# One of sixteen u·B products per sequence moved to GpSimd, and two scans exchanged, in a four-layer state-space stage

**Profile.** The page is one execution under the profiler, slowest core; times in us unless marked ns, Lnnn a source line. Parts: engine busy times, 40 slices in busy tenths (PEclk is TensorE's granted clock), DMA queues, the critical chain, the costliest instruction groups (busy, mean ns, idle before and its releaser), DMA issues.

```text
span 2401.2 us, 36107 instructions
## 1 busy us (share of the span) xinstructions
PE 2173.5 (91%) x13420; PEld 1162.4 (48%) x13420; DVE 1944.3 (81%) x2251; ACT 1358.1 (57%) x2972; POOL 1434.0 (60%) x714
## 2 busy tenths in 40 slices
PE   8999989999988888888888888888887899999999
PEld 5666654575533333333333333333332466666457
DVE  5666657647699999999999999999999466665674
ACT  4554443434566766767667676666764454554433
POOL 2343322212489988889898898889887143333130
PEclk9999999999999999999999999999998899999999
DMA  3000001000100000000000000000000000000000
GB/s 130 1 1 1 1 5 52 1 1 1 73 31 1 1 4 5 14 1 1 3 5 14 1 1 4 5 3 1 1 10 5 1 1 1 1 1 1 0 1 18
DMA packets 9403, 24.17 MB, mean 10 GB/s; under 512 B 1361, under 2 KB 5809, under 8 KB 8209
## 3 DMA queue, kind: packets, MB, share of 16 engines
q1 hardware_dynamic: 9232, 21.87, 2.6%
HBM read 20.82 MB, written 1.05 MB: 9 GB/s over the span
## 4 chain that ended last, share of the span: by engine, by line
PE 48%; DVE 30%; issue 18%; ACT 2%; POOL 1%; DMA 0%; DVEq 0%; POOLq 0%
DVE ps L1255 14%; DVE arena L1260 8%; PE ps L347 6%; PE ps L364 6%; PE ps L388 5%; PE ps L375 5%; PE ps L632 4%; PE ps L1012 3%; PE ps L944 2%; PE ps L395 2%; PE ps L352 2%; PE ps L607 2%; DVE arena L701 2%; PE ps L595 2%; DVE arena L703 2%
## 5 line engine op out<-in xcount | busy, mean ns | idle before, releaser
L1368 POOL TENSOR_TENSOR arena<-arena 128x1280 f32<-128x1280 f32 x256 | 757.5, 2964 | 119.5 <-DVE arena L1260 119.5
L1260 DVE TENSOR_TENSOR_SCAN arena<-arena,ps 128x640 f32<-128x640 f32 x512 | 761.3, 1487 | 17.7
L1012 PE MATMUL ps<-arena,rep 32*128 32x320 f32 x2048 | 420.9, 487 | 152.2 <-DVE arena L1260 139.3
L1183 ACT ACTIVATE arena<-ps 128x638 f32<-128x638 f32 x512 | 358.5, 700 | 299.1 <-PE ps L1004 286.9
L556 POOL TENSOR_TENSOR arena<-arena 128x1024 f32<-128x1024 f32 x128 | 242.3, 1893 | 426.9 <-DVE arena L491 426.9
L1004 PE MATMUL ps<-arena,rate 32*128 32x320 f32 x2048 | 420.8, 487 | 0.0
L1255 DVE TENSOR_TENSOR ps<-ps,arena 128x640 f32<-128x640 f32 x512 | 415.0, 811 | 4.9 <-PE ps L1012 4.6
L450 ACT ACTIVATE arena<-ps,arena 128x256 f32<-128x256 f32 x512 | 235.5, 472 | 270.7 <-DVE arena L485 270.7
L267 DVE COPY arena<-ps 128x512 f32<-128x512 f32 x432 | 285.8, 685 | 116.8 <-PE ps L388 73.2
L1012 PEld LDWEIGHTS ps<-arena,rep 32*128 32x128 f32 x2048 | 156.6, 185 | 418.9 <-DVE arena L1260 336.0
L264 ACT ACTIVATE arena<-ps 128x512 f32<-128x512 f32 (+2 forms) x384 | 203.1, 530 | 224.2 <-PE ps L612 72.9
(11 more groups left out here) (167 smaller groups left out, 3374.8 us busy)
## 6 DMA issues: line engine op xcount, KB each, us to landing
bq<-in_bq SPq DMA_DIRECT2D x5, 1024.0 KB, 7.2
bo<-in_bo SPq DMA_DIRECT2D x3, 1024.0 KB, 13.4
m<-in_mtaps SPq DMA_DIRECT2D x4, 512.0 KB, 6.4
resid<-in_x SPq DMA_DIRECT2D x4, 256.0 KB, 4.2
wk<-in_wk SPq DMA_DIRECT2D x2, 512.0 KB, 4.2
wv<-in_wv SPq DMA_DIRECT2D x2, 512.0 KB, 7.2
wo<-in_wo SPq DMA_DIRECT2D x2, 512.0 KB, 8.1
wf<-in_wf SPq DMA_DIRECT2D x2, 512.0 KB, 9.2
```

The lines of the kernel that those rows point to most:

```text
L1012: mm = nc.tensor.matmul(ps_u(n, k), rep[rows, q * 8:q * 8 + 8, :].rearrange("p e n -> p (e n)"), B["u"][rows, p, i, :], start=True, stop=True)
L1183: nc.scalar.activation(B["da"][:, n % DEEP, :, 1:SEQ], ps_dt_pair[:, :, 1:SEQ], ACT.Exp).then_inc(s["da"], 1)
L1260: nc.vector.tensor_tensor_scan(whole(B["h"], n % HDEEP), whole(B["da"], n % DEEP), ps_dbu(n), 0.0, ALU.mult, ALU.add).then_inc(s["h"], 1)
L1368: nc.gpsimd.tensor_tensor(both, both, B["csb"][:, p:p + 1, :].to_broadcast([P, 4, SEQ]), ALU.mult).then_inc(s["hc"], 2)
```

**Starting point.**

| what | us |
|---|---|
| median of 3 runs (lowest, highest) | 2402.15 (2397.84, 2402.24) |
| the profiled execution, its own time | 2402.89 |
| its span | 2401.2 |
| VectorE busy, whole span | 1944.3 (81%) |
| VectorE busy in 780 to 1200 us | 412.88 of 420 |
| GpSimd busy in 780 to 1200 us | 379.32 of 420 |
| ScalarE busy in 780 to 1200 us | 287.20 of 420 |
| mean of one 128 x 640 GpSimd product (line 1330) | 1.543 |

**Reference program.**

```python
dA  = exp(dt[..., None] * A)                    # per channel and state
dBu = dt[..., None] * Bm[:, :, None, :] * xi[..., None]
h   = dA[t] * h + dBu[t]                        # scan over the 320 positions
y   = sum over states of h * C[t]  + xi * D
```

**Modification.** In each sequence the product of u and B of step 2 (`APART`) is no longer VectorE's. ScalarE copies the spread u of step 2 from PSUM into an SBUF tile, GpSimd multiplies the tile by B in place, and the scan of step 2 reads it there. VectorE now takes the steps in the order 0, 1, 3, 2, 4, ... The counts that ScalarE, VectorE and TensorE wait for are fitted to that order; `burst(4)` also waits for the copy.

```diff
@@ -39,6 +39,7 @@
 DEEP, HDEEP = 4, 8
 FRONT_LEAD = 3
 FOLD_SLOT = 6
+APART = 2
 SPLIT = STATES - FRONT_LEAD
 WBANKS = 4
 Y_AT = 6 * 2 * SEQ + 4 * 2 * 2 * SEQ
@@ -854,6 +855,7 @@
             for n in ("sq", "xw", "x96"):
                 B[n] = a.take(SEQ)
             B["hn"] = a.take(CONV - 1 + SEQ)
+            B["apart"] = m1[:].rearrange("p h c -> p (h c)")[:, CONV * 2 * P + 2 * P:CONV * 2 * P + 2 * P + 2 * SEQ]
             B["pe"] = whole(B["ex"])[:, 0:BATCH * CTX]
             B["pl"] = whole(B["ez"])[:, 0:BATCH * CTX]
             assert a.at == FRONT_END
@@ -1021,6 +1023,8 @@
                 k = g * STATES + n
                 if n == 0:
                     pe.wait_ge(s["u"], g + 1)
+                if n == APART + 2:
+                    pe.wait_ge(s["ucopy"], g + 1)
                 pe.wait_ge(s["h"], k + 3)
                 more = n + 1 < STATES or ahead is not None
                 if more:
@@ -1179,7 +1183,7 @@
             def decay(n, k):
 
                 act.wait_ge(s["dtfull"], k + 1)
-                act.wait_ge(s["h"], k + 1)
+                act.wait_ge(s["h"], k + (2 if n == APART + DEEP else 1))
                 nc.scalar.activation(B["da"][:, n % DEEP, :, 1:SEQ], ps_dt_pair[:, :, 1:SEQ], ACT.Exp).then_inc(s["da"], 1)
 
             def add(g, slot):
@@ -1189,6 +1193,9 @@
 
             def states(lo, hi, g, l, p, before, after, ahead):
                 for n in range(lo, hi):
+                    if g is not None and n == APART:
+                        act.wait_ge(s["ufull"], g * STATES + n + 1)
+                        act_copy(B["apart"].rearrange("p (k t) -> p k t", k=2), ps_u_pair(n)).then_inc(s["ucopy"], 1)
                     if g is not None and (n + 1 < STATES or after is not None):
                         decay((n + 1) % STATES, g * STATES + (n + 1))
                     if before is not None and n == SPLIT:
@@ -1236,6 +1243,23 @@
                     dve.wait_ge(s["s1"], g + 1)
                     nc.vector.scalar_tensor_tensor(c, c, 0.0, cv, ALU.max, ALU.min).then_inc(s["s2"], 1)
 
+            def scan(n, g, p):
+                k = g * STATES + n
+                dve.wait_ge(s["ufull"], k + 1)
+                nc.vector.tensor_tensor(ps_dbu(n).rearrange("p (k t) -> p k t", k=2), ps_u_pair(n), B["bsb"][:, p, :].unsqueeze(1).to_broadcast([P, 2, SEQ]),
+                                        ALU.mult).then_inc(s["dbu"], 1)
+                dve.wait_ge(s["dbu"], g * (STATES - 1) + n + (0 if n > APART else 1))
+                dve.wait_ge(s["da"], k + 2)
+                dve.wait_ge(s["yfull"], g * 8 + (n // 2 + 1))
+                nc.vector.tensor_tensor_scan(whole(B["h"], n % HDEEP), whole(B["da"], n % DEEP), ps_dbu(n), 0.0, ALU.mult, ALU.add).then_inc(s["h"], 1)
+
+            def scan_apart(g):
+
+                dve.wait_ge(s["apart"], g + 1)
+                dve.wait_ge(s["da"], g * STATES + APART + 2)
+                dve.wait_ge(s["yfull"], g * 8 + (APART // 2 + 1))
+                nc.vector.tensor_tensor_scan(whole(B["h"], APART % HDEEP), whole(B["da"], APART % DEEP), B["apart"], 0.0, ALU.mult, ALU.add).then_inc(s["h"], 1)
+
             def gate(i, g, p):
 
                 dve.wait_ge(s["yfull"], g * 8 + (4 * i + 8))
@@ -1248,16 +1272,14 @@
                     if before is not None and n == 4:
                         gate(1, before[0], 1 - p)
                     if g is not None:
-                        k = g * STATES + n
                         if n == 0:
                             dve.wait_ge(s["bev"], g + 1)
-                        dve.wait_ge(s["ufull"], k + 1)
-                        nc.vector.tensor_tensor(ps_dbu(n).rearrange("p (k t) -> p k t", k=2), ps_u_pair(n), B["bsb"][:, p, :].unsqueeze(1).to_broadcast([P, 2, SEQ]),
-                                                ALU.mult).then_inc(s["dbu"], 1)
-                        dve.wait_ge(s["dbu"], k + 1)
-                        dve.wait_ge(s["da"], k + 2)
-                        dve.wait_ge(s["yfull"], g * 8 + (n // 2 + 1))
-                        nc.vector.tensor_tensor_scan(whole(B["h"], n % HDEEP), whole(B["da"], n % DEEP), ps_dbu(n), 0.0, ALU.mult, ALU.add).then_inc(s["h"], 1)
+                        if n == APART:
+                            scan(n + 1, g, p)
+                        elif n == APART + 1:
+                            scan_apart(g)
+                        else:
+                            scan(n, g, p)
                         if n == 10:
                             gate(0, g, p)
                     if ahead is not None:
@@ -1362,6 +1384,11 @@
                     if g is not None:
                         if n == 0:
                             pool.wait_ge(s["cev"], g + 2)
+                        if n == APART - 1:
+                            pool.wait_ge(s["ucopy"], g + 1)
+                            pool.wait_ge(s["bev"], g + 1)
+                            apart = B["apart"].rearrange("p (k t) -> p k t", k=2)
+                            nc.gpsimd.tensor_tensor(apart, apart, B["bsb"][:, p, :].unsqueeze(1).to_broadcast([P, 2, SEQ]), ALU.mult).then_inc(s["apart"], 1)
                         if n % 2 == 1:
                             both = B["h"][:, (n - 1) % HDEEP:(n - 1) % HDEEP + 2].rearrange("p s i t -> p (s i) t")
                             pool.wait_ge(s["h"], g * STATES + (n + DEEP + 1))
```

More of the change, by code:

```diff
@@ L149, in program @@
                             "sq xw ms lnv rs hn conv cv xr xe xl xs xi z_full z zr ze zl zg zs xd_full x96 bfull bev cfull cev "
-                            "pick zdt_full abs relu er e w l v q s1 s2 dt u dtfull ufull da dbu h hc yfull yg o_full resid")
+                            "pick zdt_full abs relu er e w l v q s1 s2 dt u dtfull ufull ucopy da dbu apart h hc yfull yg o_full resid")
         fin = phase("fin", "sq ms lnv rs xn")
```

**After the run.** The kernel now needs 1.2% more time.

| | before | after |
|---|---|---|
| median, us (lowest to highest) | 2402.19 (2397.84 to 2403.33) | 2432.26 (2426.59 to 2433.66) |
| span of the profiled execution, us | 2401.2 | 2429.0 |
| VectorE busy, whole span, us | 1944.3 | 1921.7 |
| GpSimd busy, whole span, us | 1434.0 | 1480.5 |

Each kernel ran four times. The ratio is 1.0124, with a 95% interval of 1.0103 to 1.0145: the change made the kernel slower by 30 us. VectorE does less work than before and takes longer.

A forecast was written before the change was run, and what follows sets the result against it. VectorE was taken to bound the state-space stage, busy 391.32 of 400 us. Hole 1.5 plus gate wait 0.2 minus 0.84 saved gives 0.86 us a sequence, 27 us over 32: 2429 us, range 2413 to 2440.

The forecast's parts named there:

- the hole is 1.5 us a sequence: On VectorE before product 3: it waits for TensorE's spread of u into scan 1's banks, a new hole of 1.5 us.
- the hole would be about 1.0 us with TensorE free: Before product 3: even with no other TensorE work ahead of the spread, VectorE still waits about 1.0 us.
- the gate waits 0.2 us more: At the gate behind scan 2: burst 4 and its reduction start only after scan 3, about 0.2 us more waiting.
- 0.84 us saved, GpSimd and ScalarE have room: Step 2's product leaves VectorE, saving 0.84 us; GpSimd idles 3.9 us a sequence against 1.54 needed, ScalarE more.
- The prediction's sum: Per sequence on VectorE: 1.5 + 0.2 - 0.84 = 0.86 us longer, 27 us over 32 sequences.
- The prediction's way to a shorter time: VectorE's other idle time, 26 us over the stage, absorbs the spread's wait: near 2385 us; faster by over 0.2%: 0.03.

**Why the prediction was right.**

**Direction and size.** The prediction was 2429 us (2413 to 2440), slower with a chance of 0.93; the kernel took 2432.26 us, 30 us more than before, which lies in the range.

**Main cause.** Of the 16 steps of a sequence (0 to 15) each has a product of u and B and a scan on VectorE. By exchanging the scans of steps 2 and 3 the change puts the product of step 3 ("product 3") directly behind the scan of step 1 ("scan 1"). The spread of u for step 3 must go into the PSUM banks that scan 1 reads, so TensorE can start it only when scan 1 has ended, and VectorE stands still until it is there. The trace after the change shows 53.7 us of such waits before the products, 4.6 before the change; in the sequence looked at, 1.36 us. Against that VectorE saves 25.1 us of products (415.0 to 389.9). That the exchange does this by itself is shown by two kernels that left out the product of step 2 on every engine: with the exchange 2422.47 us, without it 2390.59, and 52.0 against 10.4 us of idle time before the products. From the kernel before (2402.84 us beside them) the steps are thus 12.3 us less for the product left out, 31.9 more for the exchange, and some 10 more for the copy and the GpSimd product, which bring the time to that of the changed kernel.

**Step: "the hole is 1.5 us a sequence".** Right. In 24 of the 32 sequences VectorE is idle 1.36 or 1.37 us before product 3. By the prediction's own count, from the moment at which VectorE goes on after a scan (1.40 us after the scan's start), that is 1.45 us. In the sequence looked at the hole ends when TensorE's spread of u for step 3, begun at 1203.89 behind a reduction and a convolution, has done its work 0.85 us later. In the other eight sequences the hole is longer, up to 2.51 us, and the mean is 1.58 us; in one of them (2.47 us) TensorE began the spread for step 2 0.40 us after scan 1 had started, where in the sequence looked at it began 0.70 us ahead of scan 1. The prediction also said that the hole would be about 1.0 us with TensorE free: in a kernel with the reduction moved behind that spread it was 0.95 us. That kernel took 2429.47 us all the same, since scan 2 then ran longer beside GpSimd (64.2 us in all against 52.5).

**Step: "the gate waits 0.2 us more".** Right in kind, a little large: idle time before the gates (the instruction with which VectorE closes half a sequence) rose by 3.4 us (6.7 to 10.1), 0.1 us a sequence.

**Step: "0.84 us saved, GpSimd and ScalarE have room".** The saving is right, 25.1 us of busy time or 0.78 us a sequence, and the copy and the GpSimd product were in time: the product ended at 1204.42, scan 2 began at 1207.01. But "room" was read from idle time alone. The prediction has no term for scan 2 itself, which now reads u·B from SBUF; it took 1641 ns on average where a scan from PSUM took 1487, 0.15 us more, because it ran into GpSimd's next product (1465 ns without GpSimd's added product). The trace of the kernel before already had a sign of this: three of the 32 `scalar_tensor_tensor` of the front part, whose tensor inputs both lie in SBUF, took 3.3 to 3.4 us beside GpSimd's work, where the others took 0.80 to 0.83. By luck that instruction hid the missing term: after the change only one of the 32 was so long, 28.4 us in all instead of 34.1.

**The sum.** Over the span, in VectorE's rows: 49.2 us of new idle time before the products and 3.4 before the gates, 0.7 more in the gates, 4.9 more in the scans, 25.1 less in the products, and 8.6 less in the other instruction and in small waits: 24.5 us of the 27.8 by which the span grew, or 0.77 us a sequence where the prediction's sum (1.5 + 0.2 - 0.84) was 0.86. The other 3.3 us are not traced to a place. The rows, whole span, before (scan, product, `scalar_tensor_tensor`, gate):

```profile
L1260 DVE TENSOR_TENSOR_SCAN arena<-arena,ps 128x640 f32<-128x640 f32 x512 | 761.3, 1487 | 17.7
L1255 DVE TENSOR_TENSOR ps<-ps,arena 128x640 f32<-128x640 f32 x512 | 415.0, 811 | 4.9 <-PE ps L1012 4.6
...
L1237 DVE SCALAR_TENSOR_TENSOR arena<-arena 128x640 f32<-128x640 f32 x32 | 34.1, 1065 | 2.3 <-POOL arena L1338 1.2
L1244 DVE TENSOR_TENSOR arena<-ps,arena 128x320 f32<-128x320 f32 x64 | 30.0, 468 | 6.7 <-PE ps L1047 6.7
```

and after (scan, product, scan of step 2, gate, `scalar_tensor_tensor`):

```profile
L1254 DVE TENSOR_TENSOR_SCAN arena<-arena,ps 128x640 f32<-128x640 f32 x480 | 713.7, 1487 | 16.6
L1249 DVE TENSOR_TENSOR ps<-ps,arena 128x640 f32<-128x640 f32 x480 | 389.9, 812 | 54.1 <-PE ps L1014 53.7
...
L1261 DVE TENSOR_TENSOR_SCAN arena<-arena,m 128x640 f32<-128x640 f32 x32 | 52.5, 1641 | 0.0
...
L1268 DVE TENSOR_TENSOR arena<-ps,arena 128x320 f32<-128x320 f32 x64 | 30.7, 480 | 10.1 <-PE ps L1051 8.2
L1244 DVE SCALAR_TENSOR_TENSOR arena<-arena 128x640 f32<-128x640 f32 x32 | 28.4, 886 | 0.5 <-POOL arena L1360 0.5
```

**The other side.** The prediction's way to a shorter time was that idle time elsewhere would be absorbed, to 2385 us. It was not. Most of that idle time is a gap of about 0.035 us before each scan, and this gap stayed: 17.7 us before 512 scans, and after the change 16.6 before 480. Not forecast was how little lies behind the hole: with product and exchange both gone the kernel ran at 2390.59 us, 12 us under the kernel before for 25 us of work taken away. The second gate of a sequence then waited for TensorE (16.7 us of idle time before the gates, 6.7 before the change), and the products waited longer too (10.4 us against 4.9).

**Why the exchange was not simply a mistake.** Without it, and with the copy and the GpSimd product kept, the kernel took 2600.49 us: scan 2 then waits for that product and starts just as GpSimd begins its next one. The exchange avoids most of that collision and pays with the refill of the banks.

**What to carry to other kernels.**

Before work is taken off a busy engine's list, look what that work was covering: with two buffers taken in turn, an instruction removed or reordered between two uses of the same buffer can uncover the whole refill, here 1.36 us for a product of 0.81. And a tile moved to a place where a second engine also reads can make its reader collide with that engine, as it did here; compare the reader's duration alone (1.465 us) and beside it (1.60 to 4.16 us), since such a wait shows in these traces as a longer instruction and not as idle time.

**What the runs showed of the hardware.**

The scan with both tensor inputs in SBUF did not run beside a GpSimd product that had begun before it; it ended a fixed time after that product. Three traces agree. In the changed kernel GpSimd's product ended at 1207.27 us (1204.38 + 2.89) and the scan that started at 1207.01 ended at 1208.61, 1.34 us later. With one reduction moved behind the spread of u for step 3, GpSimd ended at 1204.49 and the scan, begun at 1203.81, at 1205.84, 1.35 us later. With the scans in order and the product on GpSimd kept, GpSimd ended at 1238.17 and the scan, begun at 1235.36, at 1239.52, 1.35 us later. Scans that read u·B from PSUM took 1.485 to 1.490 us throughout these three traces, and without GpSimd's added product, when GpSimd was idle as it began, the SBUF scan took 1.465 us.

The traces show the other way too. In the kernel that leaves out the product of step 2 and keeps the scans in order, scan 2 began at 1219.39 and ended at 1220.86; two GpSimd products begun at 1219.65 took 6.78 us together, where two took 5.78 us in the kernel before at 1218.93. Over the span its 256 products with C took 785.7 us against 757.5 before, 0.9 us a sequence.

The Trainium skill, "SBUF — State Buffer", section "SBUF: two separate sides", states that VectorE and GpSimd share a port pair as an exclusive lock, held for the whole instruction, and that a VectorE instruction with two SBUF inputs is among those that need it, against a GpSimd instruction that reads SBUF. These runs agree, with the numbers above, and show that the scan belongs to them.
